# A DiT block with a conditioned rotation: projection tiles loaded and made during attention, a new order of the projection, loads moved, ScalarE tables touched early

## What was changed

- QKV: the rows and modulation of a group are loaded one group earlier, before the last two q/k stores of the group ahead.
- Attention: the projection's weight, identity, selection matrix and bias rows are loaded or made at its start; during its last four heads the sums of the first three batches are inverted and written back, and the first group's heads and sums are loaded. ScalarE's Exp is run once on one element at the start.
- Projection: ORDER is new, and at its start group 1's operand steps stand between group 0's products (LEAD). Only the last batch's sums are inverted here. Row statistics follow each row's residual. For the last group, two of the four row tiles are normalised on VectorE, which also makes the full-precision half of the turned tiles.
- MLP: Gelu is run once on one element at the start.
- Rotation: rows are loaded before u, two groups ahead instead of all at once; the narrow strip is copied by GpSimd instead of loaded.

```diff
+def proj_tiles(nc, ctx):
+    sb = lambda n, s, d=F32: ctx.enter_context(nc.sbuf_tensor("e_" + n, s, d))
+    return {"w": sb("w", [P, W_TILES + 1, C], F32R),
+            "ident": sb("ident", [P, P]),
+            "sel": sb("sel", [H, CPAD], F32R),
+            "ot": sb("ot", [P, FULL + 1, GT]),
+            "rs_f": sb("rs_f", [H, GT])}
+def load_heads(eng, ot, o_t, b, half, sem):
+    cols = slice(half * GT, (half + 1) * GT)
+    eng.dma_start(ot[:, 0:FULL], o_t[bass.ds(b * C, FULL * P), cols].rearrange("(k p) n -> p k n", p=P)) \
+       .then_inc(sem, 16)
+    for r in range(2):
+        eng.dma_start(ot[r * REM:(r + 1) * REM, FULL], o_t[bass.ds(b * C + FULL * P, REM), cols]).then_inc(sem, 16)
...
+                sp.wait_ge(xn_ready, 1)
+                sp.wait_ge(lo_ready, NK)
+                load(1, 0)
+                def load_ahead(b, half):
                     g = 2 * b + half
-                    if not last:
-                        wait_alone(sp, xn_ready, g + 1, passed)
-                        sp.wait_ge(lo_ready, NK * (g + 1))
-                        load(b + 1, half)
+                    wait_alone(sp, xn_ready, g + 2, passed)
+                    sp.wait_ge(lo_ready, NK * (g + 2))
+                    load(b + 1 + half, 1 - half)
+                def body(b, half, more):
+                    g = 2 * b + half
+                    last = isinstance(b, int) and b == B - 1
                     for m in range(QKM):
+                        if more and m == QKM - 2:
+                            load_ahead(b, half)
                         sp.wait_ge(qk_lo[m % QR], START + (QKM // QR) * g + m // QR + 1)
                         for name, r0, r1 in (("q", 0, C), ("k", C, 2 * C)):
@@ -315,7 +344,11 @@
                     sp.wait_ge(ro_lo, 2 * (b + 1))
                     sp.dma_start(rot_s[b].rearrange("s r c -> r s c"), raw(ro[:, b % 2])).then_inc(ro_out[b % 2], 16)
-                groups(nc.sync, body)
+                with sp.Fori(0, B - 2) as b:
+                    body(b, 0, True)
+                    body(b, 1, True)
+                for g in range(2 * (B - 2), 2 * B):
+                    body(g // 2, g % 2, g + 3 < 2 * B)
...
-def stage_attention(nc, q_s, k_s, v_s, o_t, sums, ada, gates2, x2_s):
+def stage_attention(nc, q_s, k_s, v_s, o_t, sums, ada, gates2, x2_s, rsums, wproj, b_proj, early):
...
+                load_split_weight(sp, w, wproj, slice(0, C), w_in)
+                sp.dma_start(raw(w[0:REM, W_TILES]), wproj[0, FULL * P:C]).then_inc(w_in, 16)
+                sp.wait_ge(w_zeroed, 1)
+                sp.wait_ge(bias_lo, 1)
+                sp.dma_start(raw(w[REM:REM + 2, W_TILES]), raw(bs[:])).then_inc(w_in, 16)
...
+                    if last:
+                        fetch(u)
+                def fetch(u):
+                    if u == 0:
+                        for lh in range(LH):
+                            sp.wait_ge(o_out[lh], START + 16 * STORES * WHOLE)
+                        sp.dma_start(rs[:], sums[0:WHOLE].rearrange(FLAT, h=H, n=P)).then_inc(sums_in, 16)
+                    if u == 2:
+                        sp.wait_ge(rs_made, B - 1)
+                        sp.dma_start(rsums[0:WHOLE].rearrange(FLAT, h=H, n=P), rs[:]).then_inc(rs_out, 16)
+                        load_heads(sp, ot, o_t, 0, 0, first_in)
+                    if u == 3:
+                        sp.wait_ge(rs_out, 16)
+                        sp.dma_start(rs_f[:], rsums[0:H, 0:GT]).then_inc(first_in, 16)
...
+                make_identity(nc, pool, ident, zeroed, ident_made)
+                pool.wait_ge(ident_made, 1)
+                pool.memset(picks[:], 1.0).then_inc(picks_made, 1)
+                pool.wait_ge(picks_made, 1)
+                pool.affine_select(out=picks[:], in_=picks[:], compare_op=ALU.is_ge, fill=0.0, base=0,
+                                   pattern=[[1, C]], channel_multiplier=-D).then_inc(picks_made, 1)
+                pool.wait_ge(picks_made, 2)
+                pool.affine_select(out=picks[:], in_=picks[:], compare_op=ALU.is_ge, fill=0.0, base=D - 1,
+                                   pattern=[[-1, C]], channel_multiplier=D).then_inc(picks_made, 1)
+                pool.wait_ge(picks_made, 3)
+                pool.memset(raw(w[REM:P, W_TILES]), 0.0).then_inc(w_zeroed, 1)
+                pool.wait_ge(w_zeroed, 1)
...
+                dve.wait_ge(bias_hi, 1)
+                dve.tensor_tensor(bs[:, 1], bf[:], raw(bs[:, 0]), ALU.subtract).then_inc(bias_lo, 1)
+                dve.wait_ge(picks_made, 3)
+                dve.tensor_copy(sel[:, 0:C], picks[:]).then_inc(sel_made, 1)
+                dve.tensor_copy(sel[:, C:CPAD], picks[:, FULL * P:C]).then_inc(sel_made, 1)
...
+                        if last and u == 1 and s % 2 and s // 2 < B - 1:
+                            dve.wait_ge(sums_in, 16)
+                            dve.reciprocal(rs[:, s // 2], rs[:, s // 2]).then_inc(rs_made, 1)
...
+                act.wait_ge(b_in, 16)
+                act.activation(bs[:, 0], bf[:], ACT.Copy).then_inc(bias_hi, 1)
+                act.activation(table[:], bf[:, 0:1], ACT.Exp)
...
-    ORDER = (("product", 0), ("product", 1), ("operand", 0), ("product", 2), ("operand", 1), ("turn", 0),
-             ("turn", 1), ("product", 3), ("operand", 2), ("turn", 2), ("operand", 3), ("turn", 3),
-             ("operand", 4), ("turn", 4))
+    ORDER = (("product", 0), ("operand", 0), ("operand", 1), ("product", 1), ("operand", 2), ("operand", 3),
+             ("product", 2), ("turn", 0), ("operand", 4), ("turn", 1), ("product", 3), ("turn", 2), ("turn", 3),
+             ("turn", 4))
+    LAST_ROWS = (2, 3)
+    LEAD = (("product", 0), ("operand", 0), ("operand", 1), ("product", 1), ("operand", 2), ("product", 2),
+            ("operand", 3), ("product", 3), ("operand", 4))
...
+                sp.dma_start(rs_flat[:], sums[NHEAD - H:NHEAD].rearrange(flat, n=P)).then_inc(sums_in, 16)
...
+                sp.wait_ge(rs_lo, 1)
+                load_rs(0, 1)
                 sp.wait_ge(of_ready, NK)
-                sp.wait_ge(rs_lo, 1)
-                load_o(1, 0, 1)
-                load_rs(0, 1)
+                load_o(0, 1)
                 load_x(1, 0, 1)
                 load_mod(0, 1)
+                sp.wait_ge(rs_made, 1)
+                sp.dma_start(rsums[NHEAD - H:NHEAD].rearrange(flat, n=P), rs_flat[:]).then_inc(rs_out, 16)
+                sp.wait_ge(rs_lo, 2)
+                load_rs(1, 0)
                 sp.wait_ge(of_ready, 2 * NK)
-                sp.wait_ge(rs_lo, 2)
-                load_o(2, 1, 0)
-                load_rs(1, 0)
+                load_o(1, 0)
+                sp.wait_ge(rs_out, 16)
...
-                    i = dve.tensor_tensor(x2[:, half, t], x2[:, half, t], xt[:, half, t], ALU.add)
-                    if t == SUB - 1:
-                        i.then_inc(x2_ready, 1)
+                    dve.tensor_tensor(x2[:, half, t], x2[:, half, t], xt[:, half, t], ALU.add).then_inc(x2_row, 1)
+                def row_stats(g, half, t):
+                    dve.wait_ge(x2_row, SUB * g + t + 1)
+                    for a in range(2):
+                        i = dve.bn_stats(stats[:, t, a], x2[:, half, t, a * HALF:(a + 1) * HALF])
+                    return i
...
+                sums_lo(0, 0)
+                for c in range(NK):
+                    operand(0, 0, c)
+                dve.wait_ge(sums_in, 16)
+                dve.reciprocal(rs_flat[:], rs_flat[:]).then_inc(rs_made, 1)
+                for what, n in LEAD:
+                    if what == "product":
+                        for a in range(2):
+                            gate(0, 0, 0, n, a)
+                        residual(0, 0, n)
+                        if n:
+                            row_stats(0, 0, n - 1)
+                    if what == "operand":
+                        if n == 0:
+                            sums_lo(1, 1)
+                        operand(1, 1, n)
                 def body(g, b, half, more):
-                    statistics(g, half)
                     if more == 2:
                         sums_lo(g + 2, half)
+                    statistics(g, half)
+                    if more == 0:
+                        last_rows(g, half)
+                        dve.wait_ge(md_in[half], 16 * (b + 1))
                     for what, n in ORDER:
                         if what == "product" and more >= 1:
                             for a in range(2):
                                 gate(g + 1, b + half, 1 - half, n, a)
                             residual(g + 1, 1 - half, n)
+                            if n:
+                                row_stats(g + 1, 1 - half, n - 1)
                         if what == "operand" and more == 2:
                             operand(g + 2, half, n)
+                        if what == "turn" and more == 0:
+                            k = 2 * NK + n
+                            dve.wait_ge(last_hi, n + 1)
```

(127 more changed lines are left out.)

27 lines of the change are left out of this document (8 added, 19 removed).

## The computation

```python
ada = silu(c) @ W_ada + b_ada
shift_msa, scale_msa, gate_msa, shift_mlp, scale_mlp, gate_mlp = split(ada, 6)
h = modulate(layernorm(x), shift_msa, scale_msa)
q, k, v = split(h @ W_qkv + b_qkv)                      # 4 batches x 16 heads x 1024 x 36
o = softmax(q * scale @ k.T) @ v
x = x + gate_msa * (o @ W_proj + b_proj)
h = modulate(layernorm(x), shift_mlp, scale_mlp)
x = x + gate_mlp * (gelu(h @ W_fc1 + b_fc1) @ W_fc2 + b_fc2)
U, _ = qr(P)                                            # 576 x 64
R = expm(skew(silu(c) @ W.T + b))                       # 64 x 64 for each batch
out = x + ((x @ U) @ R - x @ U) @ U.T
```

## The kernel as it stood

| | |
|---|---|
| median of 3 runs | 3148.11 us (3144.75 to 3148.4) |
| the profiled execution | 3139.54 us, its span 3137.9 us |
| PE busy | 2823.0 us (90%) |
| DVE / ACT / POOL busy | 1682.8 (54%) / 1450.7 (46%) / 1434.5 (46%) us |
| mean granted TensorE clock | 0.951 |
| projection stage | 1767.5 to about 2035 us of the span |
| rotation stage | 3019.6 to 3137.9 us of the span |

### Its profile

How to read it: one execution, slowest core, us unless ns; L and a number is a source line. 1 busy time by engine, 2 the same in 40 slices (tenths; PEclk the granted TensorE clock), 3 DMA queues, 4 the chain that set the end, 5 groups by cost and what they waited for, 6 DMA issues and landing times. The chain is left out here.

```text
span 3137.9 us, 51594 instructions
## 1 busy us (share of the span) xinstructions
PE 2823.0 (90%) x16066; PEld 2289.3 (73%) x16066; DVE 1682.8 (54%) x3405; ACT 1450.7 (46%) x1863; POOL 1434.5 (46%) x1065
## 2 busy tenths in 40 slices
PE   7769999979999999999999678689999999999976
PEld 3258787846666666666666467579999999999965
DVE  4456766669998998999899355401111111111125
ACT  2122322249999999999999445511111111111112
POOL 1232323138888888888888544412222222222200
PEclk9779999979999999999999788789999999999988
DMA  6376666644334333343343357792112111111153
GB/s 202 131 262 212 234 217 218 221 116 92 85 87 94 79 92 90 84 92 86 86 93 80 127 171 219 216 320 72 37 37 72 37 37 55 54 37 38 50 163 134
DMA packets 340331, 378.73 MB, mean 121 GB/s; under 512 B 167008, under 2 KB 230120, under 8 KB 340188
## 3 DMA queue, kind: packets, MB, share of 16 engines
q1 hardware_dynamic: 330588, 357.71, 38.3%
q0 software_dynamic: 4224, 9.44, 1.7%
q10 hardware_dynamic: 5380, 9.66, 1.0%
HBM read 226.82 MB, written 158.93 MB: 123 GB/s over the span
## 5 line engine op out<-in xcount | busy, mean ns | idle before, releaser
L815 POOL TENSOR_TENSOR a_pl<-a_pf,a_ph 128x1024 fp32r<-128x1024 f32 x384 | 909.8, 2408 | 23.1 <-ACT a_pf L912 22.9
L843 DVE TENSOR_REDUCE a_mx<-a_psum_s 128x1 f32<-128x512 f32 x992 | 637.8, 684 | 92.4 <-PE a_psum_s L941 88.6
L910 ACT ACTIVATE a_ph<-a_psum_t 128x1024 fp32r<-128x1024 f32 x512 | 526.6, 1028 | 116.2 <-PE a_psum_t L958 108.9
L1562 PE MATMUL m_psum_h<-m_ht,m_w 128*128 128x256 f32 x4032 | 534.9, 284 | 30.3 <-DMA m_w<-w_s 21.0
L1514 POOL TENSOR_TENSOR m_al<-m_af,m_ah 128x256 fp32r<-128x256 f32 x288 | 212.9, 739 | 762.7 <-DVE m_ah L1523 762.7
L1523 DVE CAST m_ah<-m_af 128x256 fp32r<-128x256 f32 x288 | 84.6, 294 | 848.4 <-ACT m_af L1500 848.4
L1562 PEld LDWEIGHTS m_psum_h<-m_ht,m_w 128*128 128x128 f32 x4032 | 508.8, 189 | 34.0 <-issue 33.1
L1500 ACT ACTIVATE m_af<-m_psum_h,m_bias 128x256 f32<-128x256 f32 x288 | 137.3, 477 | 814.2 <-PE m_psum_h L1562 814.2
L1576 PE MATMUL m_psum_y<-m_w,m_ah 128*128 128x288 f32 x2304 | 504.2, 296 | 1.4 <-DVE m_y L1540 1.2
L977 PE MATMUL a_psum_o<-a_ph,a_vs 128*100 128x512 f32 x1024 | 420.0, 410 | 23.8 <-POOL a_pl L815 19.7
L978 PE MATMUL a_psum_o<-a_pl,a_vs 128*100 128x512 f32 x1024 | 404.3, 395 | 0.0
(11 more groups left out here) (225 smaller groups left out, 3106.0 us busy)
## 6 DMA issues: line engine op xcount, KB each, us to landing
a_qs<-q_s SPq DMA_DIRECT2D x192, 144.0 KB
a_ks<-k_s SPq DMA_DIRECT2D x192, 144.0 KB
w_s<-q_ws SPq DMA_DIRECT2D x64, 324.0 KB, 3.4
h_s<-p_ht SPq DMA_DIRECT2D x40, 512.0 KB, 5.1
m_ht<-h_s SPq DMA_DIRECT2D x16, 1280.0 KB, 7.8
v_s<-q_vo SPq DMA_DIRECT2D x64, 288.0 KB, 2.3
a_vs<-v_s SPq DMA_DIRECT2D x128, 144.0 KB, 4.5
q_s<-q_qko SPq DMA_DIRECT2D x32, 512.0 KB, 2.8
```

The costliest lines, as they stand in the source:

```text
L815: pool.tensor_tensor(pl[:, s % RING], pf[:, s % RING], raw(ph[:, s % RING]), ALU.subtract).then_inc(lo_pool, 1)
L843: dve.tensor_reduce(mx[:, u % 2, t, h:h + 1], p_s[:, h * 512:(h + 1) * 512], AX.X, ALU.max) \
L910: act.activation(ph[:, s % RING], p_t[:, s % 2], ACT.Exp, scale=SCALE)
L1562: m = pe.matmul(p_h[:, f % RING, 0:GM], w1[:, k, f * P:(f + 1) * P], ht[:, q, a], start=(i == 0), stop=(i == len(PASSES) - 1))
```

## On the chip

Change in run time: -2.7%.

The changed kernel takes 3059.81 us in the median of four runs (3051.42 to 3066.01), the kernel before 3146.43 us (four runs) beside it. The ratio is 0.9725, its 95% interval 0.9697 to 0.9752: 86.6 us less. The prediction had 55 us less (3093, range 3072 to 3114). The profiled execution took 3062.73 us, its span is 3061.1 us.

A forecast was written before the change was run, and what follows sets the result against it. TensorE was taken to bound attention and the MLP, leaving only waits at the seams and in the projection. 17 + 20 + 5 + 13 + 2 - 2 = 55 us, so 3148 - 55 = 3093 us, range 3072 to 3114.

The forecast's parts named there:

- the steady groups: Inside the projection: the new order covers products' 30.3 us of waits for POOL's low parts, counted as 20 us.
- The fear in the prediction: Projection: full DMA queues, late heads, ScalarE delaying groups 8 us or more; early weights delaying attention; near 3160 us; slower 0.02.
- table loads and QKV rows: Table loads and the QKV stage's earlier row loads: counted together as a gain of 2 us.
- the new work in it: Attention: the last head's fetches and added set-up cost about 2 us.
- The seam and the lead-in: Projection's start: 17 us, about 13 from earlier sums and heads, 4 to 6 from spreading group 1 among group 0's products.
- The tail: Behind the projection's last group: row-by-row statistics and rows split between DVE and ACT take about 5 us off 9.3.
- The rotation: Rotation: 13 us; about 11 from loading two groups ahead, about 2 from the dropped strip load and rows-first order.
- The MLP: MLP: bounded by TensorE, so only waits at its seams can be won; table loads share a 2 us term.

## Review

### Why the prediction was right in sign and too small in size

**Main cause.** The largest part of the 86.6 us is the new order of the projection's steady groups. With that order alone the kernel before took 3102.73 us against 3139.23; with the old order put back into the changed kernel it took 3100.44 us against 3059.81, and its projection stage 271.7 us against 225.9. A steady group is one of those in the loop, where the product of one group, the making of the next operand and the turns of the group ahead interleave. Its product starts came 23.0 us apart instead of 29.3 (six intervals, 176.1 to 138.2 us). The stretch in both kernels (busy of TensorE, its weight loads, VectorE, ScalarE and GpSimd with counts; granted clock, DMA share, GB/s), before and then changed:

```profile
1820.00:1996.00 176.00, 141.87 (x852) 123.57 (x852) 103.41 (x224) 92.19 (x153) 81.39 (x66) 0.85 0.72 216
```

```profile
1804.50:1942.70 138.20, 128.31 (x853) 113.67 (x853) 98.29 (x222) 88.78 (x147) 82.61 (x64) 0.98 0.90 271
```

**The step that failed first: the steady groups were put at 20 us and gave 37.9.** The mechanism was right: a product and three turns behind the last operand cover the wait for the low parts. The sum took only idle time: 30.3 us of waits less the two at the start, with a discount. The rows show two terms: about 34 - 10 = 24 us of idle time (176.0 - 141.9 against 138.2 - 128.3), and 13.6 us of busy time, because the same matmuls (852 and 853 in the rows) ran at a mean clock of 0.98 instead of 0.85. The first term holds a wait that the 30.3 us don't, since the profile puts it down to "issue" and not to GpSimd, although GpSimd ended the last low part at 1995.97:

```profile
1996.08 1.30 PE L1364 MATMUL p_psum_p<-p_w,p_oh 128*128 128x288 f32 x4 [4.40 <-issue]
```

The second term was at nothing in the prediction. Behind each of these waits (4.1 to 4.6 us) the product started at the 1.2 GHz level, a granted clock of 0.50, and stayed there for 3 to 6 us. That the clock is a cost of its own was shown by 28 throwaway matmuls in each such wait of the kernel before: more work, 7.8 us faster (3131.4 against 3139.23 us, ratio 0.9972). The fear in the prediction, that shorter groups meet full DMA queues and that ScalarE, with the sums before the square root, holds up every group by 8 us, wasn't met: the DMA share rose from 0.72 to 0.90, no wait for heads appeared in TensorE's list, and its waits for the sums were about 0.5 us a group.

**The second step that failed: table loads and QKV rows were counted at 2 us together and gave about 30 alone.** The prediction gave no row for its 2 us; it held that TensorE bounds attention and the MLP, so that only its waits at the seams and in the projection could be won. (By the ratios the two gave 14 us each, by the medians 14.4 and 16; the changed kernel's QKV stage is 10.2 us shorter.)

- The loads of rows a group earlier gave 14.4 us alone (3124.83 against 3139.23 us; the stage 487.8 to 474.1). TensorE showed no wait for these rows. But VectorE waited 27.7 us for them (4.8 after), and TensorE waited 17.3 us for VectorE's part of the QR factorisation, which fell to 11.6: the chain of waits runs through two engines. In all, TensorE idled 6.8 us less in the stage, and the same matmuls took 7.0 us less (439.6 to 432.6) at a mean granted clock of 0.96 instead of 0.95.
- The touched tables gave 16 us alone (3123.26 against 3139.23 us). A table load is ScalarE's loading of the tables of a function. The trace of before had 15 table loads in attention, 7 in the MLP and 3 in the projection, one for each pass of a loop, although in attention and the MLP the function never changed. 22 of the 25 went, at 1.28 us each, 28 us of ScalarE's time, of which 9.7 us in attention, 2.6 in the MLP and 1.3 in the projection reached the stages' lengths. The Trainium skill, page "ScalarE activation tables: per-element evaluation and per-set limits", section "Table sets in the compiler and the runtime", says that the back end places table loads block by block; the trace agrees, with one load at the top of a loop's pass. The Trainium skill, page "ScalarE: Activation LUTs", section "What ACT_TABLE_LOAD costs", gives about 1283 ns for the load, and the trace has 1283 ns. The same section of the Trainium skill adds about 1380 ns of drain for a switch to another set. The traces show none: at the reload of Exp, ScalarE's next instruction began 0.02 us behind the load, and just so at the load between Silu and Sqrt in the preparation, which does change the function:

```profile
142.24 1.28 ACT L2091 ACT_TABLE_LOAD   x1
143.54 0.20 ACT L2091 ACTIVATE c_col<-c_col 64x1 f32<-64x1 f32 x1
```

**What attention gave back.** The prediction had 2 us for the new work in it (the last heads' fetches and the set-up). The stage, without the wait at the seam (first score to last matmul), took 1106.4 us after and 1106.2 before, though with the tables alone it takes 1097.1: the new work cost about 9 us. About 5 us of this is at the start, where the vectors of maxima are now issued behind the projection's weights (15.5 us behind the first score, where it was 11.9); the weights' early loads do delay attention, as the prediction feared. This wait of TensorE isn't in the list of before:

```profile
PE a_psum_t L1052 <- DMA a_qs<-a_mt: 5.2, 1, 5.2
```

2.4 us more stand in the last heads, where TensorE waits for VectorE's maxima while VectorE waits 3.4 us for the sums that it inverts. The rest wasn't taken apart.

**The seam and the lead-in** (from attention's last matmul to the second group's product) were put at 17 us and gave 14.2: the wait for the reciprocal sums fell by 12.8 us, as forecast (13), but interleaving group 1's operands gave 1.4 us, not 4 to 6. Both waits for low parts in the lead-in stayed (3.73 and 4.22 us), since the last operand still stands straight ahead of group 1's product.

**The tail** (from the last group's product to the projection's last turn) was put at 5 us and gave 3.1: TensorE's wait for the last normalised rows fell by 2.2 us (9.3 to 7.1). The product and turns ahead of it took 1.3 us less (19.97 to 18.65), with less of the lower clock, and the turns behind it 0.4 us more (6.82 to 7.23), since two waits of 1.1 us for VectorE's half of the turned tiles replaced three of 0.8 us or less for ScalarE's.

**The rotation** was put at 13 us, and the pair of traces gave 16.1: 1.8 in the wait for its first rows (13.2 to 11.4; 2 were forecast) and 14.3 behind it. The old rotation varies from 106.9 to 110.7 us over five traces behind that wait, the new one from 95.7 to 96.4 over two, so that 10.5 to 15 us is the surer figure. The reason was half wrong. The store was said to wait behind all the row loads, and loading two groups ahead was said to be worth 11 us. With all eight groups loaded ahead again and only the strip left out, the stage took 102.2 us: the depth is worth about 6 us and the strip, with the order of the first loads, 4.7 to 8.5. The strips' issues held the issuing engine for up to 4.08 us each, so that the first store was issued only at 3054.39 us. The Trainium skill, page "DMA: Bandwidth & Descriptors", section "Why small descriptors are slow (HBM only)", names fixed costs for each packet that weigh at 256 bytes, the strip's size. The trace of before agrees in kind: in the rotation its 4096 packets of 256 bytes took 18.6 ns each, those of 2304 bytes, the rows', 109.5 ns, a sixth of the time for a ninth of the bytes.

**The MLP** was given nothing beyond the table loads. Its column is 5.9 us shorter: 1.8 of this is the wait for the rotation's first rows, 2.9 the table loads (first to last matmul 962.9 us before, 960.0 with the tables alone, 958.8 in the changed kernel), and 1.2 no run takes apart.

### What to carry to other kernels

Price an idle stretch of TensorE as the wait plus what the granted clock loses behind it; the second term was half as large as the first here (13.6 to 24 us). Count the waits in the order of time as well as in the list by releaser, which can put one of them elsewhere. Look for table loads inside loops in ScalarE's list of instructions, and follow a wait for VectorE one engine further before calling its inputs off the path. When several engines make an operand in turn, put the last operand's making far ahead of the product, behind work that needs nothing from them.

### What the runs showed of the hardware

- In the kernel before, TensorE was at the 1.2 GHz level for 3 to 6 us of the product behind each wait of 4.1 to 4.6 us. Behind one of them, with 0.66 us of work in 5 ahead: 18 matmuls of 288 columns in 4.48 us, where 34 followed in the next 5 us. Throwaway matmuls in the wait brought the full clock back before the product.
- A table load takes 1.28 us and stood in every pass of a hardware loop, even where only one function was used. One use of the function just ahead of the loop removed it from the passes. The next instruction began 0.02 us behind the load, whether the function changed (Silu to Sqrt) or not (Exp to Exp).
- Loads of 64 columns (256 bytes a row) took 18.6 ns a packet, loads of whole rows (2304 bytes) 109.5 ns, and an issue of 512 such strips held the issuing engine for up to 4.08 us.
- In unchanged code, the preparation took 156 to 169 us from trace to trace, with the granted clock at 0.84 in a trace with a short and at 0.77 in one with a long preparation.
